# A decoder layer on one core: statistics, reciprocals and input splits of the cross attention in other turns

## The diff under test

Five things move; no operation is added or taken away.

- VectorE: the statistics of the input two sequences ahead go from turn (1,3) to turn (2,0), and the masked reciprocals from the last turn of each quad (k = 3) to the one before (k = 2).
- ScalarE: the two halves of the normalisation go from turn (3,1) to (2,2) and (3,1), and the rounding of x from behind turn (3,2) to between the two exponentials of (3,3).
- GpSimd: the four small operations on the scale go ahead of the residual of quad 3, the store and the load of the next residual.
- SyncE: the transfer of the row sums of quad 0 goes ahead of the transfer of the maxima's rows of quad 2 and of a half of the next stack.

```diff
+        STATS_AT, RECIPROCALS_AT = (2, 0), 2
...
@@ SyncE @@
                         stack_aux(b + 1, 0)
+                    sums_out(g, 0)
                     stack_negmax(b, 2)
                     if not last:
                         wait_alone(sp, tile_low, 4 * (b + 2), (consts, 4))
                         stack_half(b + 1, 0, 0, sp)
-                    sums_out(g, 0)
...
@@ GpSimd @@
                         stack_half(b + 1, 0, 1, nc.gpsimd)
+                    if not tail:
+                        norm_scale(b + 2)
                     if not first:
                         residual(b - 1, g - 1, 3)
                         wait_alone(pool, y_done, g + QUADS, (consts, 5))
                         store_y(b - 1)
                         load_res(b)
-                    if not tail:
-                        norm_scale(b + 2)
...
@@ ScalarE @@
+                def normalised_part(b, k):
+                    if k == 0:
+                        act.wait_ge(scale_done, b + 1)
+                        if not (static(b) and b == 0):
+                            act.wait_ge(xs_low, b)
+                    nc.scalar.activation(xn[:, k, :], x_in[:, k, :], ACT.Identity, bias=shift[:, k:k + 1],
+                                         scale=rstd[:, k:k + 1]).then_inc(xn_done, 1)
...
                             output(g + q - 1, (q - 1) % QUADS)
+                        if (q, k) == (3, 3) and not tail:
+                            x_high(b + 2)
                         exps(where, b, q, k, 1)
...
+                            if (q, k) == (2, 2):
+                                normalised_part(b + 2, 0)
                             if (q, k) == (2, 3):
                                 context_high(b + 2)
                             if (q, k) == (3, 1):
-                                normalised(b + 2)
-                            if (q, k) == (3, 2):
-                                x_high(b + 2)
+                                normalised_part(b + 2, 1)
...
@@ VectorE @@
-                        if (q, k) == (1, 3) and not tail:
+                        if (q, k) == STATS_AT and not tail:
                             normalise(b + 2)
-                        if k == TBL - 1 and not (first and q == 0):
+                        if k == RECIPROCALS_AT and not (first and q == 0):
                             masked_reciprocal(g + q - 1, b + (q - 1) // QUADS, (q - 1) % QUADS)
```

More of the change, by code:

```diff
@@ L1259, in normalised @@
                 def normalised(b):
-                    act.wait_ge(scale_done, b + 1)
-                    if not (static(b) and b == 0):
-                        act.wait_ge(xs_low, b)
                     for k in range(CT):
-                        nc.scalar.activation(xn[:, k, :], x_in[:, k, :], ACT.Identity, bias=shift[:, k:k + 1],
-                                             scale=rstd[:, k:k + 1]).then_inc(xn_done, 1)
+                        normalised_part(b, k)
+                def normalised_part(b, k):
[5 more added lines that the diff above has]
+                                         scale=rstd[:, k:k + 1]).then_inc(xn_done, 1)
                 def x_high(b):
```

## The program it belongs to

```python
def _layernorm(x, axis=-1, eps=1e-05):
    m = jnp.mean(x, axis=axis, keepdims=True)
    v = jnp.var(x, axis=axis, keepdims=True)
    return (x - m) / jnp.sqrt(v + eps)
...
    q = jnp.einsum('oc,bct->bot', Wq, target) + bq[None, :, None]
    k = jnp.einsum('oc,bcs->bos', Wk, source) + bk[None, :, None]
    v = jnp.einsum('oc,bcs->bos', Wv, source) + bv[None, :, None]
...
    dot = jnp.einsum('bhdt,bhds->bhts', q, k) / math.sqrt(HEAD_DIM)
    mask = target_mask[:, :, :, None] * source_mask[:, :, None, :]
    dot = mask * dot - (1.0 - mask) * NEG
    amap = jax.nn.softmax(dot, axis=-1) * mask
    out = jnp.einsum('bhts,bhds->bhdt', amap, v)
...
x = x + _L0_xattn_ref(_layernorm(x, axis=-1), ctx_2048, ...)
```

## The kernel as it stood

| what | before |
|---|---|
| median of three runs | 3019.73 us (3019.2 to 3022.58) |
| the profiled execution's own time | 3024.8 us |
| its span in the profile | 3023.3 us |
| TensorE busy, share of the span | 2648.8 us, 88% |
| VectorE busy, share of the span | 1931.0 us, 64% |
| ScalarE busy, share of the span | 1352.9 us, 45% |
| GpSimd busy, share of the span | 1040.0 us, 34% |
| stretch 1400 to 2360 us: TensorE, VectorE, ScalarE, GpSimd busy | 822.63, 786.35, 641.02, 523.99 us |

### One profiled run, no edit

The page is one execution under the profiler, slowest core; times in us unless marked ns, Lnnn a source line. Parts: engine busy times, 40 slices in busy tenths (PEclk is TensorE's granted clock), DMA queues, the critical chain, the costliest instruction groups (busy, mean ns, idle before and its releaser), DMA issues. The chain is left out here.

```text
span 3023.3 us, 49992 instructions
## 1 busy us (share of the span) xinstructions
PE 2648.8 (88%) x15042; PEld 1814.2 (60%) x15043; DVE 1931.0 (64%) x3971; ACT 1352.9 (45%) x2725; POOL 1040.0 (34%) x1209
## 2 busy tenths in 40 slices
PE   7999999999999999995788889888888434299997
PEld 6888888888888888884333333333333111166665
DVE  6555566656555666554888878888888278444443
ACT  4333444444333444432477766776666322022221
POOL 2111122211111222213355565566555346432322
PEclk9999999999999999997899999999999666599999
DMA  3110011122110111103666777777776264455554
GB/s 112 42 42 28 13 42 42 42 84 70 43 42 0 42 42 42 42 28 88 113 121 135 140 128 130 133 137 131 132 138 114 54 230 158 157 98 104 98 104 77
DMA packets 140545, 265.50 MB, mean 88 GB/s; under 512 B 39217, under 2 KB 42161, under 8 KB 138945
## 3 DMA queue, kind: packets, MB, share of 16 engines
q1 hardware_dynamic: 111376, 195.58, 29.1%
q0 software_dynamic: 24496, 60.72, 9.7%
q10 hardware_dynamic: 4608, 8.39, 0.8%
HBM read 139.43 MB, written 64.90 MB: 68 GB/s over the span
## 5 line engine op out<-in xcount | busy, mean ns | idle before, releaser
L1420 DVE TENSOR_REDUCE b_negmax<-b_ps_s 128x2 f32<-128x1024 f32 x512 | 616.8, 1221 | 117.6 <-PE b_ps_s L1563 114.2
L1292 ACT ACTIVATE b_probs<-b_ps_s 128x1024 f32<-128x1024 f32 x512 | 517.1, 1022 | 258.3 <-PE b_ps_s L1574 257.2
L260 POOL TENSOR_SCALAR probs<-probs,rinv 128x256 f32<-128x256 f32 x256 | 242.2, 946 | 1099.7 <-DVE rinv L412 1099.7
L294 ACT ACTIVATE probs<-ps_s,negmax 128x128 f32<-128x128 f32 x256 | 94.2, 368 | 480.6 <-DVE negmax L405 480.6
L1563 PE MATMUL b_ps_s<-b_stack 54*128 54x512 f32 x1024 | 228.8, 444 | 80.0 <-ACT b_probs L1292 50.1
L1574 PE MATMUL b_ps_s<-b_stack 56*128 56x512 f32 x1024 | 255.1, 496 | 49.4 <-DVE b_negmax L1420 30.8
L1574 PEld LDWEIGHTS b_ps_s<-b_stack 56*128 56x128 f32 x1024 | 97.9, 189 | 333.6 <-issue 183.9
L1585 PE MATMUL b_ps_o<-b_probs,b_v_stack 128*32 128x512 f32 x2048 | 283.6, 627 | 5.2 <-ACT b_probs L1292 5.2
L516 PE MATMUL ps_proj<-xT_h,wq_h 128*128 128x512 f32 x512 | 215.6, 421 | 0.0
L2181 POOL DMA_INDIRECT out<-e_y,e_place_int x71 | 110.8, 1560 | 277.1 <-DVE e_y L2244 174.7
L516 PE MATMUL ps_proj<-xT_h,wq_l 128*128 128x512 f32 x512 | 201.2, 393 | 0.0
(11 more groups left out here) (299 smaller groups left out, 6730.1 us busy)
## 6 DMA issues: line engine op xcount, KB each, us to landing
b_stack<-b_split SPq DMA_DIRECT2D x240, 128.0 KB
e_row<-rows_by_expert SPq DMA_DIRECT2D x71, 258.0 KB, 3.2
x_in<-in_x SPq DMA_DIRECT2D x16, 1024.0 KB, 7.5
b_out_tiles<-row_sum_inverses SPq DMA_DIRECT2D x64, 256.0 KB
x<-acc SPq DMA_DIRECT2D x15, 1024.0 KB, 5.1
b_stack<-b_late SPq DMA_DIRECT2D x96, 128.0 KB
acc<-in_x SPq DMA_DIRECT2D x8, 1024.0 KB, 6.0
acc<-x SPq DMA_DIRECT2D x8, 1024.0 KB, 5.7
```

The lines of the kernel that those rows point to most:

```text
L260: nc.gpsimd.tensor_scalar(probs[:, s, P:3 * P], probs[:, s, P:3 * P], rinv[:, s, 1:2], None, ALU.mult).then_inc(probs_done, 1)
L294: nc.scalar.activation(probs[:, s, 0:P], ps_s[s][:, 0:P], ACT.Exp, bias=negmax[:, s, 0:1], accum_out=rowsum[:, s, 0:1])
L1292: nc.scalar.activation(probs[:, k % 2, p, :, :], ps[:], ACT.Exp, scale=0.25).then_inc(e_done, 1)
L1420: nc.vector.tensor_reduce(negmax[:, k, p, :], ps[:], AX.X, ALU.max, negate=True).then_inc(m_reduced, 1)
```

## Expected

Only TensorE's waits for VectorE and ScalarE in the cross attention, some 950 of 3020 us, can be won, no operation being removed. 3020 - 23 gained + 8 for losses = 3005 us, between 2986 and 3021.

## Timing with the edit

The kernel needs nearly the same time, 0.39% less.

The changed kernel takes 3008.43 us (median, 3002.52 to 3018.65) against 3021.56 us for the kernel before (3012.95 to 3031.42), 20 executions of each: a ratio of 0.9961 (95% interval 0.9951 to 0.9972), so 0.39% or some 12 us faster. The profiled execution took 3018.65 us, its span is 3017.1 us; it is the longest of the 20, so it shows less of the gain than the median.

What follows compares the result with a forecast made beforehand.

Steps and rivals of the forecast that it cites:

- VectorE's work at the borders: Cross attention, where quads start: moving statistics and reciprocals away returns about two thirds of TensorE's 30.8 us maxima waits, 20 us.
- Splitting the normalisation and moving the rounding of x: Cross attention, ScalarE: splitting, and rounding x beside the key projection, gives 2 to 3 us of TensorE's waits for exponentials.
- The loss to a stack transfer: End of quad 3: gains inside it partly lost to the next stack transfer; 8 us off, together with the late sums.
- Sums too late for the reciprocal of turn (3,2): Quad 3: reciprocal comes under 4 us after its sums are sent; 8 us off, together with the stack loss.
- The way to a slower kernel: Sums later in all 16 sequences, VectorE stands up to 2 us, TensorE follows: about 3030 us; chance of slower 0.13.

## Looking back

### Why the prediction was right, and where its steps failed

The prediction was 3005 us (2986 to 3021), 0.70 for faster; measured were 3008.43 us, 0.9961 of before. The direction was argued and came out. That the sum came within 4 us is in part luck: what the change gives and what takes it back were both put too low, and the two errors offset each other.

**The main cause.** VectorE's statistics and reciprocals no longer stand between two quads, so TensorE hardly waits there for row maxima: these waits of the exponential scores fell from 30.8 to 2.7 us over the cross attention. The gain needs ScalarE's and GpSimd's part as well: with that part taken out the border waits were gone too, but quad 3 became longer and the kernel took 1.0010 of before. Of what the whole change gives, about half is taken back at one place. TensorE comes earlier to the end of quad 1 and waits there for the next sequence's first stack (the split queries and keys that the scores read), 12.4 us instead of 4.1 us over 15 sequences. Behind 9 of these 11 waits its clock fell to 0.50 for three to seven microseconds, where it fell behind 5 of 7 before. A 512 KB copy sent right behind that stack decides it: sent later, in quad 2, it takes the changed kernel to 0.9889 of before and the kernel before only to 0.9971. So with this wait nearly gone the change is worth 0.82% (about 0.5 to 1.2%), some 25 us, and with it 0.39%, some 12 us; the 13 us between them are known to about 2 to 24 us.

**VectorE's work at the borders, expected to give back 20 of 30.8 us:** in waits it gave more, 28 us. As time it can't be read alone, since it needs the other parts: with the reciprocals put back the kernel took 1.0051 of before, with the sums sent in the old order 1.0050, with the statistics put back 0.9990.

**Splitting the normalisation and moving the rounding of x, expected to give 2 to 3 us of the waits for ScalarE:** in these waits it came out, the maxima scores waited 46.6 us for exponentials instead of 50.1 us. As a term of the sum it was mis-sized, because it was added as if it were independent of the others. Leaving ScalarE's and GpSimd's part out of the change took the time from 0.9961 to 1.0010 of before, some 15 us (about 7 to 22); alone it gave 0.9988 (0.9972 to 1.0003), some 4 us or nothing. With the copy moved the same holds: VectorE's and SyncE's part alone took 1.0069 of before, ScalarE's and GpSimd's alone 0.9968, both together 0.9889. The traces show one reason that the prediction didn't have. Without this part VectorE's masking of the reciprocals in turn (3,2) runs beside GpSimd's subtraction for the input split and lasts until that ends, 2.2 us instead of 0.18 us in most sequences (19.2 us together, against 2.2 us in the changed kernel), and quad 3 lasted 14.42 us instead of 13.81 us. That this overlap makes quad 3 longer is read from the traces; no run took it out alone.

**The loss to a stack transfer, placed at the end of quad 3:** the mechanism was right and the place wrong. At the end of quad 3 the waits for the stack and its maxima's rows fell from 3.4 to 1.2 us; at the end of quad 1 those for the stack rose by 8.3 us. In the trace of before, 7 of the 11 waits for the stack behind the first one already stood at the end of quad 1; the prediction went by the end of quad 3.

**Sums too late for the reciprocal of turn (3,2):** this happened, not in every sequence. VectorE stood 10.9 us for sums in 9 waits, up to 3.6 us, where the kernel before had 0.9 us. Behind these TensorE waited some 6 us for maxima, in quads 2 and 3. The 8 us that were taken off for both losses were too few: the stack took some 13 us by itself, and the fall of the clock behind its waits was not in the sum.

**The way to a slower kernel, sums late in every sequence (3030 us):** two runs show that late sums can make it slower. With the sums of quad 0 sent in the old order VectorE stood some 3 us in each sequence, in quad 1, and the kernel took 3038 us; sending them first is what keeps the change on the fast side. With the copy moved and ScalarE's and GpSimd's part left out, VectorE stood 30.5 us for sums in 14 waits in quad 3, and the kernel took 3045 us; the overlap with GpSimd adds to that one.

**Still open:** why the sums of quad 2 land later without ScalarE's part, which of ScalarE's and GpSimd's moves is the one that is needed, and how much of the gain the statistics carry; one trace each shows the waits, no run isolates them.

### What to carry to other kernels

Work moved off a border pays only up to the next thing that the freed engine runs into: list every transfer that it waits for in the same stage, however short the wait, since an earlier arrival lengthens it. Moves on several engines whose programs wait for each other are not a sum; take one out at a time before a term is credited to it. Look also at what runs on another engine at the new place: a small operation moved there can become a long one. A large transfer issued right behind a small urgent one is a cheap thing to move; on top of the change moving it gave 0.72%, more than the change's own 0.39%, and on the kernel before 0.29%.

### What the runs showed of the hardware

A wait of TensorE of about a microsecond can cost twice: in the changed kernel 1.21 us of waiting were followed by windows with a granted clock of 0.50, and eight matmuls took 1.61 instead of 1.06 us. It isn't certain to follow: after a wait of 1.15 us at the same place in another sequence, and after 1.34 us at the border of quad 0 before the change, the clock stayed at 1.00. The Trainium skill, page "TensorE: Matmul & The Clock Gate", section "Part 1: The HAM clock gate", states two levels, 1.2 and 2.4 GHz; the whole windows at 0.50 and at 1.00 agree with them.

The stack's six transfers of 128 KB are sent from SyncE and GpSimd within 2.5 us. In the changed kernel, with the 512 KB copy right behind them, TensorE's wait for them ended 6.3 us after the last one was sent; with the copy sent later it ended after 5.5 us (medians of 11 waits each). The Trainium skill, page "DMA: Bandwidth & Descriptors", section "Issuing engines are not separate DMA queues", states that transfers started by ScalarE, SyncE or GpSimd run on the same 16 DMA engines and interleave; the moved copy agrees with it (waits 12.4 to 3.4 us), and no run here separates the two queues.

A VectorE operation can be held by one of GpSimd. With ScalarE's and GpSimd's part put back, a VectorE product of 128x16 that takes 0.17 us elsewhere lasted until GpSimd's subtraction of 128x1024 ended (2.20 us beside one of 2.40 us), in 9 of 15 sequences. A VectorE reduction that reads scores from PSUM took its usual 1.22 us inside such a subtraction (in the changed kernel, at 1807.98 us).
